# A 16-item transformer block on one core: the eight Q and K units of the next item move from the projection stage into attention

## The edit

For the next item, the eight Q and K units become filler matmuls of attention, four per step from step 22 on, in the score banks of PSUM; each unit's high and low halves are taken by ACT and DVE in the step after its last matmul. `project` keeps the four V units, and the last tile's chain is put after units 8, 9, 10 and 11. The scores for the row maxima are moved earlier: 26 groups and two guards in `feed_1` instead of 19 and two, the rest in steps 1 to 20. The layer norm of z tile 0 moves into `feed_1`, the turn of z tile 0 to its unit 1 and that of z tile 1 to its unit 4. The Q and K parts of later items lie in the first 256 columns of each row of `g_all`, so a copy reads runs of 256 elements. The copies into the stacks of item i start once the last transposed scores of item i-1 are done. For the second item the eight units run after attention of the first.

```diff
--- before
+++ after
...
-FEED_AT = {0: S(0), 1: S(1, 2), 2: S(3), 3: S(4), 4: S(5), 5: S(6) + [("G", 0)], 6: S(7), 7: S(8, 9), 8: S(10), 9: S(11),
-           10: S(12, 13), 11: S(14), 12: [("G", 1)] + S(15), 13: S(16), 14: S(17, 18)}
+FEED_AT = {0: S(0), 1: S(1, 2), 2: S(3, 4), 3: S(5), 4: [("G", 0)] + S(6), 5: S(7, 8), 6: S(9), 7: S(10, 11), 8: S(12),
+           9: S(13), 10: [("G", 1)] + S(14, 15), 11: S(16, 17), 12: S(18, 19, 20), 13: S(21), 14: S(22, 23, 24), 15: S(25)}
 FEED_USES = [u for j in sorted(FEED_AT) for u in FEED_AT[j]]
-STEP_USES = {s: S(20 + s) for s in range(5, 24)}
-STEP_USES.update({1: S(19), 2: S(20, 21), 3: S(22), 4: S(23, 24), 25: [("G", 3)]})
-STEP_USES[9].append(("G", 2))
+STEP_USES = {s: S(25 + s) for s in range(1, 19)}
+STEP_USES[5].append(("G", 2))
+STEP_USES[20] = [("G", 3)]
...
-TAIL_CTX, TAIL_W, TAIL_ROWS, TAIL_H2 = 1, 3, 4, 7
+TAIL_CTX, TAIL_W, TAIL_ROWS, TAIL_H2 = 8, 9, 10, 11
...
-QUOTA = [4] * 7 + [5] * 40
+QUOTA = [4] * 7 + [5] * 4 + [6, 5] * 5 + [5] * 9 + [4] * 5 + [5] * 12
...
+EARLY, UNIT_MMS, UNIT_STEP, UNIT_QUOTA = 8, 3 * DK, 22, 4
...
-FILLERS = [_jobs[sum(QUOTA[:s]):sum(QUOTA[:s + 1])] for s in range(STEPS)]
+_units = [("Q", u, n) for u in range(EARLY) for n in range(UNIT_MMS)]
+FILLERS = [_units[max(0, s - UNIT_STEP) * UNIT_QUOTA:max(0, s + 1 - UNIT_STEP) * UNIT_QUOTA] +
+           _jobs[sum(QUOTA[:s]):sum(QUOTA[:s + 1])] for s in range(STEPS)]
...
+UNIT_EVAC = {step_of("Q", u) + 1: u for u in range(EARLY)}
...
-NORMS = {("h2", 0): (16, 18, 20), ("h2", 1): (28, 30, 31), ("h2", 2): (40, 42, 44)}
-Z_TAIL_STATS, Z_TAIL_NORM = {6: 0, 8: 1}, {7: 0, 9: 1}
-Z_STATS, Z_NORM, Z_TURN = {4: 2, 9: 3}, {6: 2, 11: 3}, {0: 0, 3: 1, 8: 2, 13: 3}
+NORMS = {("h2", 0): (16, 18, 20), ("h2", 1): (27, 28, 30), ("h2", 2): (40, 42, 44)}
+Z_TAIL_STATS, Z_TAIL_NORM = {11: 0}, {}
+Z_STATS, Z_NORM, Z_TURN = {1: 1, 4: 2, 9: 3}, {0: 0, 2: 1, 6: 2, 11: 3}, {1: 0, 4: 1, 8: 2, 13: 3}
...
-        qk_parts = g_all[:].rearrange("p a j t -> p (a j) t")[:, 0:4 * DK, :].rearrange(
-            "p (m s d) t -> p m s d t", m=2, s=2)
+        qk_first = g_all[:].rearrange("p a j t -> p (a j) t")[:, 0:4 * DK, :].rearrange(
+            "p (m s d) (c t) -> p m s d c t", m=2, s=2, c=2)
+        qk_later = g_all[:, :, :, 0:T // 2].rearrange("p s (m d c) t -> p m s d c t", m=2, d=DK)
...
+        def qk_parts(i):
+            return qk_later if i else qk_first
+        def unit_ps(i, j):
+            return (score_ps if i else dense_ps)[j % 2]
...
-            def stack_parts(i, first=False):
-                for m, kinds in enumerate(((0, 0, 1), (0, 1, 0))):
-                    if first:
-                        sp.wait_ge(low_split, (m + 1) * 2 * DK if m == 0 else SPLITS)
-                    if first and m == 1:
+            def stack_parts(i, m):
+                if i == 0:
+                    sp.wait_ge(low_split, SPLITS if m else 2 * DK)
+                    if m == 1:
                         sp.wait_ge(bo_filled, 1)
-                    sp.wait_ge(qkv_low, QKV * i + DK * (m + 1))
-                    for part, kind in enumerate(kinds):
-                        for j in range(HPT):
-                            sp.dma_start(stacks[DH * part:DH * (part + 1), m, j],
-                                         qk_parts[DH * j:DH * (j + 1), m, kind]).then_inc(stacked, 16)
+                elif m == 0:
+                    sp.wait_ge(p_filled, NG * i)
+                sp.wait_ge(qkv_low, QKV * i + DK * (m + 1))
+                for part, kind in enumerate(((0, 0, 1), (0, 1, 0))[m]):
+                    for j in range(HPT):
+                        sp.dma_start(stacks[DH * part:DH * (part + 1), m, j].rearrange("p d (c t) -> p d c t", c=2),
+                                     qk_parts(i)[DH * j:DH * (j + 1), m, kind]).then_inc(stacked, 16)
...
-                stack_parts(i)
+                stack_parts(i, 0)
+                if i > 1:
+                    rows_out(i - 1, TT - 1)
+                stack_parts(i, 1)
                 steps(i)
-                rows_out(i, TT - 1)
...
+            def unit_high(i, j):
+                m, n = j // DK, j % DK
+                act.wait_ge(qkv_filled, QKV * i + j + 1)
+                if m < 2:
+                    act.activation(qk_parts(i)[:, m, 0, n], halves(unit_ps(i, j)), ACT.Identity,
+                                   bias=bs_qk[:, m, n:n + 1]).then_inc(qkv_high, 1)
+                else:
+                    act.activation(v_hi[:, n], heads_of(unit_ps(i, j)), ACT.Copy).then_inc(qkv_high, 1)
             def project(i, first):
-                for j in range(QKV):
-                    m, n = j // DK, j % DK
-                    act.wait_ge(qkv_filled, QKV * i + j + 1)
-                    if m < 2:
-                        act.activation(qk_parts[:, m, 0, n], dense_ps[j % 2][:], ACT.Identity,
-                                       bias=bs_qk[:, m, n:n + 1]).then_inc(qkv_high, 1)
-                    else:
-                        act.activation(v_hi[:, n], dense_ps[j % 2][:].rearrange("p (h d) -> p h d", h=NH),
-                                       ACT.Copy).then_inc(qkv_high, 1)
+                for j in range(0 if first else EARLY, QKV):
...
+                    if s in UNIT_EVAC and not first and i + 1 < B:
+                        unit_high(i + 1, UNIT_EVAC[s])
...
+            def unit_mm(i, j, step):
+                m, n = j // DK, j % DK
+                ps = unit_ps(i, j)
+                if step == 0:
+                    if j == 0:
+                        pe.wait_ge(side_low, side(i - 1, ("z", TT - 1)) + 1 if i else TT)
+                    if i == 0 and n == 0:
                         pe.wait_ge(low_split, DK * (m + 1))
-                    ps = dense_ps[j % 2]
                     if j >= 2:
                         pe.wait_ge(qkv_low, QKV * i + j - 1)
-                    elif j == 1 and not first:
-                        pe.wait_ge(out_ready, TT * i - TT + 1)
-                    for k in range(DK):
-                        for ws, zs in ((w_hi, z_hi), (w_hi, z_lo), (w_lo, z_hi)):
-                            if m < 2:
-                                a, b = ws[:, m, k, n * P:(n + 1) * P], zs[:, k]
-                            else:
-                                a, b = zs[:, k, n * P:(n + 1) * P], ws[:, m, k]
-                            last = pe.matmul(ps[:], a, b, start=(k == 0 and ws is w_hi and zs is z_hi),
-                                             stop=(k == DK - 1 and ws is w_lo))
-                    last.then_inc(qkv_filled, 1)
+                    elif i:
+                        pe.wait_ge(maxed, NU * i)
+                k, part = divmod(step, 3)
+                ws, zs = ((w_hi, z_hi), (w_hi, z_lo), (w_lo, z_hi))[part]
+                if m < 2:
+                    a, b = ws[:, m, k, n * P:(n + 1) * P], zs[:, k]
+                else:
+                    a, b = zs[:, k, n * P:(n + 1) * P], ws[:, m, k]
+                mm = pe.matmul(ps[:], a, b, start=(step == 0), stop=(step == UNIT_MMS - 1))
+                if step == UNIT_MMS - 1:
+                    mm.then_inc(qkv_filled, 1)
+            def project(i, first):
+                for j in range(0 if first else EARLY, QKV):
+                    for step in range(UNIT_MMS):
+                        unit_mm(i, j, step)
...
+                    elif kind == "Q" and not first and i + 1 < B:
+                        unit_mm(i + 1, t, n)
+                    elif kind == "F" and not first:
...
+                    pe.wait_ge(qkv_low, QKV * (i + 1))
...
+            def unit_low(i, j):
+                m, n = j // DK, j % DK
+                dve.wait_ge(qkv_high, QKV * i + j + 1)
+                if m < 2:
+                    dve.scalar_tensor_tensor(qk_parts(i)[:, m, 1, n], halves(unit_ps(i, j)), bs_qk[:, m, n:n + 1],
+                                             qk_parts(i)[:, m, 0, n], ALU.add, ALU.subtract).then_inc(qkv_low, 1)
+                else:
+                    dve.tensor_tensor(v_lo[:, n], heads_of(unit_ps(i, j)), v_hi[:, n],
+                                      ALU.subtract).then_inc(qkv_low, 1)
             def project(i, first):
-                for j in range(QKV):
-                    m, n = j // DK, j % DK
-                    dve.wait_ge(qkv_high, QKV * i + j + 1)
-                    if m < 2:
-                        dve.scalar_tensor_tensor(qk_parts[:, m, 1, n], dense_ps[j % 2][:], bs_qk[:, m, n:n + 1],
-                                                 qk_parts[:, m, 0, n], ALU.add, ALU.subtract).then_inc(qkv_low, 1)
-                    else:
-                        dve.tensor_tensor(v_lo[:, n],
-                                          dense_ps[j % 2][:].rearrange("p (h d) -> p h d", h=NH), v_hi[:, n],
-                                          ALU.subtract).then_inc(qkv_low, 1)
+                for j in range(0 if first else EARLY, QKV):
...
```

(97 more changed lines are left out.)

## The program it belongs to

```python
h = layernorm(x, gamma1, beta1)                    # x: (16, 512, 512)
Q, K, V = (split_heads(h @ W + b) for W, b in ((Wq, bq), (Wk, bk), (Wv, bv)))   # 16 heads of 32
attn = softmax(causal(Q @ K.T / sqrt(32)))
x1 = x + merge_heads(attn @ V) @ Wo + bo
h2 = layernorm(x1, gamma2, beta2)
x2 = x1 + gelu(h2 @ W1 + b1) @ W2 + b2             # d_ff = 2048
out = x + g[:, None, None] * (x2 - x)
```

## The kernel as it stood

| What | Value |
|---|---|
| Measured time, median of three | 2848.01 us |
| Profiled execution: time and span | 2844.71 us, 2843.0 us |
| PE busy | 2677.1 us (94%) |
| DVE busy | 1932.7 us (68%) |
| ACT busy | 1409.5 us (50%) |
| Chain that ended last | PE 65%, DVE 24%, issue 5% |
| Mean granted clock of TensorE | 0.974 |

### Its profile

How to read it: one execution, slowest core, us unless ns; L and a number is a source line. 1 busy time by engine, 2 the same in 40 slices (tenths; PEclk the granted TensorE clock), 3 DMA queues, 4 the chain that set the end, 5 groups by cost and what they waited for, 6 DMA issues and landing times.

```text
span 2843.0 us, 50936 instructions
## 1 busy us (share of the span) xinstructions
PE 2677.1 (94%) x19518; PEld 1454.7 (51%) x19518; DVE 1932.7 (68%) x4272; ACT 1409.5 (50%) x2339; POOL 661.9 (23%) x1310
## 2 busy tenths in 40 slices
PE   7858999999999999999999999999999999999989
PEld 5534554555555455555545555554555555455544
DVE  3575776858677685857768586776858677685852
ACT  3374453736446373644637355462735546273541
POOL 1242130402213041221313122131312213131220
PEclk9658999999999999999999999999999999999999
DMA  4212011020201102020020202002020200202000
GB/s 131 77 60 49 20 39 45 24 64 20 64 20 36 48 24 62 22 64 20 29 54 24 60 24 64 18 27 58 24 60 24 60 18 30 60 24 60 16 16 15
DMA packets 61314, 117.62 MB, mean 41 GB/s; under 512 B 19344, under 2 KB 19344, under 8 KB 60560
## 3 DMA queue, kind: packets, MB, share of 16 engines
q1 hardware_dynamic: 55392, 112.77, 14.7%
q10 hardware_dynamic: 5680, 1.60, 0.3%
HBM read 46.69 MB, written 16.78 MB: 22 GB/s over the span
## 4 chain that ended last, share of the span: by engine, by line
PE 65%; DVE 24%; issue 5%; ACT 3%; POOL 2%; ACTq 1%; SPq 0%; DMA 0%; DVEq 0%; POOLq 0%
PE dense L771 19%; PE dense L735 17%; PE dense L785 11%; DVE pt_lo L982 7%; DVE score L1090 6%; PE trans L687 2%; PE dense L798 2%; PE score L832 2%; PE trans L668 2%; PE value L854 2%; PE trans L798 2%; PE trans L771 1%; DVE st L1001 1%; ACT probs L547 1%; DVE ctx_rows L1104 1%
## 5 line engine op out<-in xcount | busy, mean ns | idle before, releaser
L785 PE MATMUL dense<-w_hi,g_all 128*128 128x512 f16 x2048 | 653.6, 379 | 2.5 <-DVE out_sb L1122 2.5
L557 ACT ACTIVATE probs<-trans,small 128x512 f32<-128x512 f32 (+1 forms) x704 | 517.7, 738 | 262.0 <-PE trans L687 187.4
L982 DVE TENSOR_TENSOR pt_lo<-probs,pt_hi 128x512 f16<-128x512 f32 (+1 forms) x704 | 495.5, 707 | 175.2 <-ACT pt_hi L512 100.6
L447 POOL TENSOR_SCALAR_AFFINE_SELECT probs<-probs 128x128 f32<-128x128 f32 (+2 forms) x704 | 301.0, 430 | 881.7 <-ACT probs L557 880.4
L547 ACT ACTIVATE probs<-dense,b,small 128x512 f32<-128x512 f32 x240 | 186.5, 777 | 522.5 <-PE dense L771 522.5
L512 ACT ACTIVATE pt_hi<-probs 128x512 f16<-128x512 f32 (+1 forms) x704 | 409.2, 581 | 23.3 <-POOL probs L447 22.1
L785 PE MATMUL dense<-w_lo,g_all 128*128 128x512 f16 x1024 | 387.7, 379 | 0.0
L771 PE MATMUL dense<-h_hi,w_hi 128*128 128x512 f16 x960 | 364.8, 380 | 1.4 <-DVE h_lo L969 1.4
L771 PE MATMUL dense<-h_lo,w_hi 128*128 128x512 f16 x960 | 364.6, 380 | 0.0
L771 PE MATMUL dense<-h_hi,w_lo 128*128 128x512 f16 x960 | 364.5, 380 | 0.0
L1090 DVE CUSTOM_DVE_ANT_0 score<-score,mask_wide 128x512 f32<-128x512 f32 (+1 forms) x512 | 316.6, 629 | 5.3 <-PE score L826 5.2
(11 more groups left out here) (176 smaller groups left out, 4467.4 us busy)
## 6 DMA issues: line engine op xcount, KB each, us to landing
stacks<-g_all SPq DMA_DIRECT2D x384, 128.0 KB, 2.4
xn<-in_x SPq DMA_DIRECT2D x64, 256.0 KB, 2.7
out<-out_sb SPq DMA_DIRECT2D x64, 256.0 KB, 2.1
base<-in_x SPq DMA_DIRECT2D x60, 256.0 KB, 2.8
g_all<-in_L_cond_W SPq DMA_DIRECT2D x4, 2048.0 KB, 8.3
stacks<-max_rows SPq DMA_DIRECT2D x128, 4.0 KB, 1.7
base<-in_x ACTq DMA_DIRECT2D x2, 512.0 KB, 5.2
stacks<-in_L_cond_Wq SPq DMA_DIRECT2D x1, 1024.0 KB, 8.3
```

The lines of the kernel that those rows point to most:

```text
L447: pool.affine_select(out=own, in_=own, compare_op=ALU.is_ge, fill=0.0, base=0, pattern=[[0, heads], [1, P]], channel_multiplier=-1).then_i ...
L557: act.activation(probs[:, g % 3, 0:width], trans_ps[g % 2][:, 0:width], ACT.Exp, bias=log_p, scale=exp_scale).then_inc(exp_done, 1)
L785: mm = pe.matmul(ff_ps[:], gsrc[:, j, t * P:(t + 1) * P], wsrc[:, j], start=(n == 0), stop=(n == F_MMS - 1))
L982: dve.tensor_tensor(pt_lo[:, g % 2, 0:width], probs[:, g % 3, 0:width], pt_hi[:, g % 3, 0:width], ALU.subtract).then_inc(p_low, 1)
```

## A guess before measuring

PE was taken to bound the kernel in every stage. About 6 us lost against 2.5 us won gave 3.5 us an item, times 14 or 15: +50 us, so 2895 us, range 2825 to 2945.

## Timing with the edit

The edit cost 9.3% of the run time.

The changed kernel takes 3110.91 us (median of four, 3107.48 to 3113.35), the kernel before 2846.48 us in the same comparison: ratio 1.0929, 95% interval 1.091 to 1.0948. It is slower by 264 us. Fifteen times the first feed-forward stage of one item runs with the scores of the next; spread over these, the loss is 17.6 us an item.

The account below looks back on a forecast made before the run.

Parts of the forecast that it names:

- the last tile's chain: End of the projection stage: PE idle about 2.7 us before the last tile's turn and 1.4 us after it, every item.
- z tile 0: Start of the feed-forward stage: its norm waits for unit 0's gelu and halves, so PE loses some 1.9 us an item.
- filling PE's idle time: In attention: moved matmuls, with later score-free steps and longer fillers, fill PE's idle time and win 2 to 3 us an item.
- The stack copies: Copies into the stacks, in shorter runs: should just be ready in time, with a few us of risk.
- The way in which it was to end faster: Two V units hide the tail chain, attention regains most idle time: 3 us an item, about 2805 us; chance of faster 0.18.

## Looking back

### Why the prediction was wrong

The prediction was 2895 us, slower by 50, with a range up to 2945; the kernel took 3110.91 us. The direction was right. The sum missed the largest term.

**The step that failed: the moved scores stood in the sum at nothing.** Losses were counted only for the last tile's chain and for z tile 0. The scores for the row maxima, moved from attention into the first feed-forward stage, appeared only on the side of the gain ("the later score-free steps and the longer fillers should win 2 to 3 us an item"), and PE was taken to bound that stage as before. The new places of the scores were not followed unit by unit. A use is one score group or one guard, and it fills one PSUM bank of scores until DVE has read it. With 28 uses in the feed-forward stage, three of its 16 units hold three uses, and there are two score banks. The third use waits for DVE's read of the first; DVE serves it only after the gelu halves of the unit before. That is the main cause of the measured outcome: three holes of about 2.5 us in each of 15 items. The waits of PE for scores rose from 36.2 us to 119.7 us in the whole run, and PE was busy 57.6 of the stage's 67.7 us, where it had been busy 49.1 of 50.1 us. Shown twice: spreading the same 28 uses so that no unit holds more than two, with everything else of the change kept, brought 3110.9 us down to 2958.7 us; and the kernel before, with nothing but three such units made in it, rose from 2845.4 to 3020.4 us.

**The second term that was not in the sum: the clock.** After the three holes PE ran dense matmuls 0.43 us apart, at 1.2 GHz, for about 3 us each time. PE was busy 99.3 us longer with the same instructions, and the mean granted clock fell from 0.974 to 0.944. Matmuls without any use, put into the three holes, kept the clock there at full speed and brought 3110.9 us to 3057.3 us, although some 21 us were lost again in that kernel to longer stretches at half clock elsewhere. So the clock behind these holes costs about 75 us (an estimate, 54 + 21), beside some 96 us of waits; the kernel without three-use units lost about 12 us of that again behind the chain's hole, and 152 us were measured. The hole ahead of the last tile's turn has such a stretch behind it too, which the prediction did not count either; it is a part of the 98 us of the chain, below.

**What filling PE's idle time wins: right at the low end.** It was said that the moved matmuls win only 2 to 3 us an item in attention. Between the first transposed score and the last value matmul an item took 80.3 us before and 97.6 us after. The 96 matmuls that moved in are worth 20.6 us at 0.215 us each, and seven score matmuls of 384 columns that moved out about 1.2 us (an estimate, by starts 0.17 us apart); so about 2 us an item were won. PE's idle time in that stretch fell from 3.7 to 2.3 us.

**The chain of the last tile, and z tile 0: right in the waits, not in the clock.** Predicted were 2.7 us idle ahead of the last tile's turn, 1.4 us behind it, and 1.9 us at the turn of z tile 0. The trace shows 2.53, 1.42 and 1.79 us in an item. With K put back into the projection stage, so that the chain lies among eight units, and z tile 0 normalised there again, the kernel that has no unit with three score uses went from 2958.7 to 2860.5 us: 98 us, in which PE's busy time fell by 39.2 us (2718.8 to 2679.6) with the same matmuls, so that a good third is the clock.

**The stack copies: harmless.** A few us of risk were named. The shorter runs raised the packets from 61314 to 141955, but no wait of PE for them is in the trace.

The sum as it was measured, step by step from one kernel to the next: 152 us for units with three score uses, 98 us for the chain and z tile 0 with their clock, and 15 us left over, 265 us, against 264 us measured (the runs of the kernel before gave 2846.5 us beside the changed kernel and 2845.4 us beside the others). What the left-over 15 us consist of was not tested; the kernel that still has them shows waits of 1.6 us an item for the last V unit's low half and 1.0 us at the context turn, against what attention wins.

**The way in which it was to end faster** (the two V units hide the chain, 2805 us) did not come about, as the 2.53 us show.

### What to carry to other kernels

When work is moved between stages, count for each slot of the receiving stage how many uses of a buffer fall into it, and follow the consumer's own order: the first use more than there are buffers waits for the consumer's whole backlog (here 2.75 us in one unit), not for one read. Judge a hole on TensorE by its length and by the matmuls behind it, for here the clock added about three quarters of the holes' own price again (75 us on 96 us, an estimate). And a latency chain needs a certain amount of independent work around it: with 20.6 us less in the stage that hid it, and with z tile 0's norm moved behind a gelu, 5.7 us of waits were exposed in every item.

### What the runs showed of the hardware that was not expected

In the changed kernel pauses of 2.4 to 2.8 us were followed by the clock of 1.2 GHz, three times in each item. In the kernel before, between 280 and 2740 us, the mean granted clock is 1.00.

The length of a pause alone does not decide it. The kernel before, with three uses put into three of its units, has the same pause at the same place in two successive items, with the slow clock behind the first and the full clock behind the second:

```profile
1391.79 0.50 PE L826 MATMUL score<-stacks 96*128 96x384 f16 x1 [2.40 <-DVE max_rows L1083]
1392.09 0.63 PE L771 MATMUL dense<-h_hi,w_hi 128*128 128x512 f16 x1
...
1571.20 0.34 PE L826 MATMUL score<-stacks 96*128 96x384 f16 x1 [2.39 <-DVE max_rows L1083]
1571.37 0.38 PE L771 MATMUL dense<-h_hi,w_hi 128*128 128x512 f16 x1
```

The pause of 1.79 us at the turn of z tile 0 had no slow matmuls behind it in the changed kernel; with the extra matmuls in the three holes it had about seven behind it in every second item.

How much a pause costs varies too. The hole ahead of the last tile's turn is 2.53 us in the changed kernel and in the one with at most two uses. In the second the turn itself ran slower (435 ns a matmul in the mean, against 305 ns), and the dense matmuls were slow for seven starts after it, against five. Why the fall comes earlier there, or not at all in some items, the runs do not tell. Between the kernels compared here it came to 12 us and to 21 us in the whole run.
